# Gated linear attention with a channel-mix layer: low-rank weights staged through a bias tile, one scaling step moved from ScalarE to VectorE, and 96 unread products at the opening

## The chip, the cores and the metric

The kernel runs on all 8 cores of one Trainium2 chip. Each core works on its own sequence of 4096 tokens with 1024 features, and no core waits for another. The metric is the device time of one execution in microseconds, that of the slowest core. The profiler gives for each core a span (first to last instruction) and the clock that was granted to TensorE, which here has two levels, 1.2 and 2.4 GHz (0.50 and 1.00 in the rows).

## The reference

Per sequence, with 4 heads of 256 keys and 512 values:

```python
q, k, v = heads(x @ Wq) / 16, heads(x @ Wk), heads(x @ Wv)
gk = heads(log_sigmoid(x @ gk_w1 @ gk_w2 + gk_b2) / 16)      # low rank: 1024 -> 16 -> 1024
S = S * exp(g_t) + k_t (outer) v_t;   o_t = q_t @ S           # scan over the tokens
o = rms_norm(o) * g_norm_w * silu(x @ Wg)
x = layernorm(x + o @ Wo)
xr, xk = mixes of x and the token before it (mu_r, mu_k)
x = layernorm(x + sigmoid(xr @ W_r.T) * (square(relu(xk @ W_k.T)) @ W_v.T))
```

## The kernel before

Time is cut into 16 tiles of 256 tokens. In the first half of the program the attention runs over the tiles with `WV`, `WG`, `WQ`, `WK` resident in SBUF; in the second half the output projection `WO` and the channel mix run over the same tiles. The two halves overlap in the last attention tile (`LAST`), where the eight parts of the first output tile, two chunks of tokens by four, are woven between the scan steps. The order of every engine is written out by hand in one block per engine, with semaphores named by tables (`did`, `landed`, `at`). TensorE executes its block strictly as written.

**The opening.** All weights are loaded on GpSimd's DMA queue, which also casts them from fp32 to bf16. Its order is the first half of the transposed input tile 0 (`XB`, semaphore `xa`), four quarters of the first block of `WV` (`wv0` to `wv3`) with the second half of tile 0 (`x0`) after the first of them, then `GW1`, input tile 1 (`x1`), four copies of `gk_w2` into the rows 32n+1 to 32n+16 of `GW2`, and then the other blocks of `WV` (`wv4` to `wv6`), `WK`, `WQ`, `WG`. TensorE (line 628) runs the value products of tile 0 as the quarters land, then `z_product(0)` (line 493, the first low-rank factor), then the value products of tile 1, then `gate_part` (line 508, the second factor: `GW2` times `ZB`), `z_product(1)`, and from there the long sequence of `v_unit` (line 518), `k_unit` and `q_unit` (line 538). `ZB` is the bf16 copy that VectorE makes of the low-rank result (line 1066).

**The bias rows.** `gk_b2` is added by the same product: rows 0, 32 and 64 of `GW2` hold three bf16 pieces that sum to the fp32 bias. SyncE's queue loads the bias into rows 0, 32 and 64 of the fp32 tile `BROW`, VectorE casts it (`BHI`), subtracts, casts the rest (`BMI`), subtracts again, and copies the pieces into `GW2` (lines 1047 to 1058, semaphore `vb`). `BROW`, `BHI` and `BMI` lie in the memory of `V[1]`, so ScalarE's first copy into `V[1]` waits for the last of these steps.

**The scaling of WO.** `g_norm_w` is folded into `WO` in eight steps, each 128x2048 bf16: `scale_wo(n, r)` for half n and quarter r. VectorE does six (line 1167), the last one, (1, 1), in slot 0 of tile `LAST`. ScalarE does (1, 2) and (1, 3) in slots 0 and 1 (line 978, semaphore `awo`). Before slot 2 of that tile, TensorE waits for all of half 1 and goes on with `output_part` (line 602).

## Time and profile before

| | |
|---|---|
| median of 3 runs | 1446.36 us (1445.79 to 1578.3) |
| time of the profiled execution | 1445.21 us |
| its longest span (core 1) | 1443.6 us |
| spans of the 8 cores | 1439.8 to 1443.6 us |
| TensorE busy, core 1 | 1402.4 us, 97% |
| VectorE, ScalarE, GpSimd busy | 61%, 43%, 17% |
| mean granted TensorE clock | 0.993 to 0.995 |

The time of an execution is that of its slowest core, so it is 1.6 us above core 1's span. The rows quoted below are of core 1 unless the line above them says otherwise. Matmuls are pipelined: the time of one product in a row includes its way through the array, so the spacing of two starts is shorter than the duration. In a timeline, a row has the start and the length of a group of like instructions, what they are, their number, and in brackets how long the engine had been idle and what ended it. Groups of rows are referred to as [rows 1] and so on.

### The profile page before, as it was taken

To read this page: it belongs to the slowest core of one execution; us is meant where nothing else is said; L and a number is where in the kernel's file an instruction comes from. 1 tells how busy PE (TensorE), PEld (TensorE's weight loads), DVE (VectorE), ACT (ScalarE), POOL (GpSimd) and SP (SyncE) were. 2 spreads that over 40 slices of the span, in tenths; PEclk is the share of its full clock that TensorE was granted. 3 is DMA by queue.
4 is the path that set the end of the run, shared out by engine and by line. 5 is a ranking of instruction groups with operands and counts; after the bars stand their busy time and mean duration, and the time that the engine had idled before them with its cause. 6 is when DMAs were issued, how large, how long until landed. Compare 5 with 4: busy or idle time off the path is not lost.

```text
span 1443.6 us, 25799 instructions; the slowest of 8 cores (1439.8 to 1443.6 us)
## 1 busy us (share of the span) xinstructions
PE 1402.4 (97%) x8320; PEld 789.2 (55%) x8320; DVE 874.4 (61%) x1433; ACT 620.0 (43%) x979; POOL 238.4 (17%) x656
## 2 busy tenths in 40 slices
PE   4999999999999999999999999999999999999996
PEld 1655565565565565565556554555555555555553
DVE  2466676666667666667667674655555555565554
ACT  1536446446455455554654633333333333333332
POOL 3011111111111111111111112222222222222221
PEclk9999999999999999999999999999999999999998
DMA  9981143243134135144112199255545444444411
GB/s 140 173 126 43 28 78 63 50 73 67 45 67 74 37 67 81 30 67 81 38 30 52 38 242 248 65 117 118 117 122 119 103 105 108 103 103 103 103 44 59
DMA packets 158263, 127.26 MB, mean 88 GB/s; under 512 B 135283, under 2 KB 135539, under 8 KB 154806
## 3 DMA queue, kind: packets, MB, share of 16 engines
q1 hardware_dynamic: 151670, 93.90, 27.8%
q0 software_dynamic: 6464, 31.72, 14.6%
q8 instruction: 71, 1.16, 0.3%
q14 instruction: 58, 0.48, 0.1%
HBM read 90.73 MB, written 44.04 MB: 93 GB/s over the span
## 4 chain that ended last, share of the span: by engine, by line
PE 95%; DMA 2%; issue 1%; ACT 1%; POOL 1%; DVE 0%; DVEq 0%; ACTq 0%; POOLq 0%
PE PS L518 30%; PE PS L602 15%; PE PS L538 15%; PE PS L796 8%; PE PS L809 8%; PE PS L822 7%; PE PS L578 4%; PE PS L592 4%; PE PS L572 2%; DMA WV<-wv 2%; PE PS L508 1%; PE PS L560 1%; PE PS L493 0%; ACT WO L978 0%; ACT F L862 0%
## 5 line engine op out<-in xcount | busy, mean ns | idle before, releaser
L1142 DVE SCALAR_TENSOR_TENSOR U<-U,EAC,PS 128x512 f32<-128x512 f32 x240 | 168.6, 744 | 128.6 <-PE PS L592 128.6
L518 PE MATMUL PS<-WG,XB 128*128 128x512 bf16 x1024 | 241.7, 379 | 0.0
L518 PE MATMUL PS<-WV,XB 128*128 128x512 bf16 x992 | 228.0, 381 | 2.8 <-DMA WV<-wv 0.9
L602 PE MATMUL PS<-WO,OT 128*128 128x512 bf16 x1024 | 225.9, 380 | 2.8 <-ACT WO L978 2.8
L602 PEld LDWEIGHTS PS<-WO,OT 128*128 128x128 bf16 x1024 | 100.2, 98 | 124.2 <-issue 4.4
L518 PEld LDWEIGHTS PS<-WG,XB 128*128 128x128 bf16 x1024 | 99.0, 98 | 119.7 <-issue 2.7
L518 PEld LDWEIGHTS PS<-WV,XB 128*128 128x128 bf16 x992 | 96.3, 98 | 117.0 <-issue 8.0
L892 ACT ACTIVATE OG<-PS 128x512 bf16<-128x512 f32 x128 | 76.4, 597 | 168.0 <-PE PS L578 161.0
L407 POOL TENSOR_SCALAR MSQ<-SSQ 128x1 f32<-128x1 f32 x128 | 24.4, 190 | 745.5 <-ACT OG L892 745.4
L882 ACT ACTIVATE GR<-PS 128x512 bf16<-128x512 f32 x128 | 76.3, 597 | 138.2 <-PE PS L518 135.7
L1159 DVE SCALAR_TENSOR_TENSOR OG<-PS,RSD,GR 128x512 bf16<-128x512 f32 x128 | 96.0, 750 | 59.6 <-POOL RSD L410 56.1
L538 PE MATMUL PS<-XB,WK 128*128 128x256 bf16 x1024 | 118.8, 273 | 0.7 <-ACT V L875 0.7
L538 PE MATMUL PS<-XB,WQ 128*128 128x256 bf16 x1024 | 117.2, 273 | 0.0
L875 ACT CAST V<-PS 128x512 bf16<-128x512 f32 x128 | 74.6, 587 | 95.8 <-PE PS L518 88.8
L796 PE MATMUL PS<-XK,WKK 128*128 128x256 bf16 x1024 | 114.4, 273 | 0.0
L809 PE MATMUL PS<-WR,XR 128*128 128x512 bf16 x512 | 113.1, 379 | 0.0
L822 PE MATMUL PS<-WF,HH 128*128 128x512 bf16 x512 | 113.1, 379 | 0.0
L538 PEld LDWEIGHTS PS<-XB,WQ 128*128 128x128 bf16 x1024 | 100.1, 98 | 17.7
L538 PEld LDWEIGHTS PS<-XB,WK 128*128 128x128 bf16 x1024 | 99.5, 98 | 18.4 <-issue 1.1
L796 PEld LDWEIGHTS PS<-XK,WKK 128*128 128x128 bf16 x1024 | 100.1, 98 | 15.2 <-issue 0.4
L1151 DVE TENSOR_SCALAR SB<-U,EAC 128x512 bf16<-128x512 f32 x248 | 107.8, 477 | 0.0
L1008 ACT ACTIVATE RS<-XY 128x1024 f32<-128x1024 f32 x31 | 32.8, 1057 | 156.6 <-DVE XY L1275 137.0
(113 smaller groups left out, 1596.7 us busy)
## 6 DMA issues: line engine op xcount, KB each, us to landing
og<-OG SPq DMA_DIRECT2D x64, 256.0 KB, 2.7
XY<-x SPq DMA_DIRECT2D x16, 1024.0 KB, 6.0
out<-XY SPq DMA_DIRECT2D x31, 512.0 KB, 3.6
XB<-xt POOLq DMA_DIRECT2D x15, 512.0 KB, 6.8
WG<-wg POOLq DMA_DIRECT2D x4, 1024.0 KB, 71.8
wobf<-wo POOLq DMA_DIRECT2D x4, 1024.0 KB, 11.4
WO<-wobf SPq DMA_DIRECT2D x2, 2048.0 KB, 13.3
WV<-wv POOLq DMA_DIRECT2D x3, 1024.0 KB, 28.4
```

What stands on the lines that cost most here:

```text
L518: mm = t.matmul(bank(b), XB[i % 3][:, k * 256 + c * 128:k * 256 + c * 128 + 128], W[:, g * 4096 + k * 512:g * 4096 + (k + 1) * 512], start ...
L538: mm = t.matmul(bank(b, e * 256, e * 256 + 256), W[:, m * 1024 + k * 128:m * 1024 + (k + 1) * 128], XB[i % 3][:, k * 256:(k + 1) * 256], s ...
L602: mm = t.matmul(PS[:, b * 512 + n * 512:b * 512 + (n + 1) * 512], OT[j % 2][:, k * 256 + c * 128:k * 256 + c * 128 + 128], WO[:, n * 8192 ...
L796: mm = t.matmul(PS[:, b * 512 + e * 256:b * 512 + (e + 1) * 256], WKK[:, m * 1024 + k * 128:m * 1024 + (k + 1) * 128], XK[j % 2][:, k * 25 ...
L809: mm = t.matmul(PS[:, b * 512 + n * 512:b * 512 + (n + 1) * 512], XR[j % 2][:, k * 256 + c * 128:k * 256 + c * 128 + 128], WR[:, n * 4096 ...
L822: mm = t.matmul(PS[:, b * 512 + n * 512:b * 512 + (n + 1) * 512], HH[j % 2][:, k * 256 + c * 128:k * 256 + c * 128 + 128], WF[:, n * 4096 ...
L875: a.copy(V[i % 2][:, c * 2048 + g * 512:c * 2048 + (g + 1) * 512], bank(place.get(("v", i, c, g), 0))).then_inc(*did("av", i, c, g))
L882: a.activation(gr(i, c, h), bank(place.get(("g", i, c, h), 0)), AF.Silu).then_inc(*did("ag", i, c, h))
L892: a.activation(og(i, c, h), bank(place.get(("o", i, c, h), 0)), AF.Square, accum_out=SSQ[:, k:k + 1]).then_inc(*did("asq", i, c, h))
L1142: v.scalar_tensor_tensor(us, us, EAC[pi % 3][:, m * 2 + pc:m * 2 + pc + 1], bank(DB[e]), ALU.mult, ALU.add).then_inc(*did("vst", i, c, h, e))
L1151: v.tensor_scalar(SB[:, m * 512:(m + 1) * 512], U[:, m * 512:(m + 1) * 512], EAC[i % 3][:, m * 2 + c:m * 2 + c + 1], None, ALU.mult).then_ ...
L1159: v.scalar_tensor_tensor(og(i, c, h), bank(place.get(("o", i, c, h), 0)), RSD[:, k:k + 1], gr(i, c, h), ALU.mult, ALU.mult).then_inc(*did( ...
```

## The change

On GpSimd's queue, tile 0 is loaded in one piece, the first block of `WV` in two halves rather than four quarters, tile 1 ahead of `GW1`, and the four loads into `GW2` are gone. SyncE's queue loads `gk_w2` four times in fp32 into `BROW`, beside the bias rows, and one VectorE cast of the whole of `BROW` makes `GW2`. `z_product(0)` stands after the products of tile 1. `idle_products` are products of 128x256 into an unused half of the bank `SC`: 72 of the zeroed tile `ZB` at the start, 12 of `XB[0]` behind the wait for `x1`, and 12 ahead of the wait for `wv4`. VectorE zeroes `ZB` first. `scale_wo(1, 2)` moves from ScalarE's slot 0 to VectorE's slot 1, and ScalarE does (1, 3) in slot 0.

```diff
@@ SyncE
+            s.wait_ge(*at("vi", 0))
             for r in (0, 32, 64):
-                s.wait_ge(*at("vi", 0))
                 s.dma_start(out=BROW[r:r + 1, :], in_=b2_d[:, :]).then_inc(*landed("brow", r))
+            for n in range(4):
+                s.dma_start(out=BROW[32 * n + 1:32 * n + 17, :], in_=gw2_d[:, :]).then_inc(*landed("brow", "w", n))
@@ GpSimd
-                g.dma_start(out=WV[:, n * 1024:(n + 1) * 1024],
-                            in_=wv_d[0, :, n * 1024:(n + 1) * 1024]).then_inc(*landed("wv%d" % n, 0))
-
-            g.dma_start(out=XB[0][:, 0:1024], in_=xt_d[0, :, 0:1024]).then_inc(*landed("xa", 0))
+                g.dma_start(out=WV[:, n * 2048:(n + 1) * 2048],
+                            in_=wv_d[0, :, n * 2048:(n + 1) * 2048]).then_inc(*landed("wv%d" % n, 0))
+
+            load_xt(0)
             load_v(0)
-            g.dma_start(out=XB[0][:, 1024:2048], in_=xt_d[0, :, 1024:2048]).then_inc(*landed("x0", 0))
-            for n in range(1, 4):
-                load_v(n)
+            load_v(1)
+            load_xt(1)
             g.dma_start(out=GW1[:, :], in_=gw1_d[:, :]).then_inc(*landed("gw1", 0))
-            load_xt(1)
-            g.wait_ge(*at("vi", 1))
-            for n in range(4):
-                g.dma_start(out=GW2[32 * n + 1:32 * n + 17, :], in_=gw2_d[:, :]).then_inc(*landed("gw2", n))
@@ TensorE
+            def idle_products(count, tile=ZB):
+
+                for _ in range(count):
+                    t.matmul(bank(SC, 256, 512), tile[:, 0:128], tile[:, 0:256], start=True, stop=True)
+
+            t.wait_ge(*at("vwarm", 0))
+            idle_products(72)
...
-                    if tile == 0:
-                        if kp == 0:
-                            t.wait_ge(*at("xa", 0))
-                        if kp == 2:
-                            t.wait_ge(*at("x0", 0))
-                        t.wait_ge(*at("wv%d" % kp, 0))
-                    elif kp == 0:
-                        z_product(0)
-                        t.wait_ge(*at("x1", 1))
+                    if kp == 0:
+                        t.wait_ge(*at("x%d" % tile, tile))
+                    if tile == 1 and kp == 0:
+                        idle_products(12, XB[0])
+                    if tile == 0 and kp % 2 == 0:
+                        t.wait_ge(*at("wv%d" % (kp // 2), 0))
...
+            z_product(0)
             for p in range(3):
                 gate_part(0, p)
             z_product(1)
+            idle_products(12, XB[0])
             t.wait_ge(*at("wv4", 0))
...
-                    t.wait_ge(*at("vwo", 1, 1))
+                    t.wait_ge(*at("vwo", 1, 2))
                     t.wait_ge(*at("awo", 3))
@@ ScalarE
-                if n < 2:
-                    if n == 0:
-                        a.wait_ge(*at("wo1", 0))
-                    ap = WO[:, 8192:16384].rearrange("p (q r f) -> p q r f", q=4, r=4)[:, :, 2 + n, :]
-                    a.activation(ap, ap, AF.Identity, scale=gnw[2 + n]).then_inc(*did("awo", 2 + n))
+                if n == 0:
+                    a.wait_ge(*at("wo1", 0))
+                    ap = WO[:, 8192:16384].rearrange("p (q r f) -> p q r f", q=4, r=4)[:, :, 3, :]
+                    a.activation(ap, ap, AF.Identity, scale=gnw[3]).then_inc(*did("awo", 3))
@@ VectorE
+            v.memset(ZB[:, :], 0.0).then_inc(*did("vwarm", 0))
             v.memset(BROW[:, :], 0.0).then_inc(*did("vi", 0))
-            v.memset(GW2[:, :], 0.0).then_inc(*did("vi", 1))
...
-            v.wait_ge(*at("brow", 64))
-            v.tensor_copy(BHI[:, :], BROW[:, :]).then_inc(*did("vb", 0))
+            v.wait_ge(*at("brow", "w", 3))
+            v.tensor_copy(GW2[:, :], BROW[:, :]).then_inc(*did("vb", 0))
...
-                if n == 0:
-                    scale_wo(1, 1)
+                if n < 2:
+                    scale_wo(1, 1 + n)
```

The opening of TensorE's program before. `XB_59` and `XB_60` are input tiles 0 and 1, `GW_68` is `GW1`, `GW_69` is `GW2`:

```order
L628 MATMUL PS<-WV,XB_59 128x512 x16
L493 MATMUL PS<-XB_59,GW_68 32x256 x8
L628 MATMUL PS<-WV,XB_60 128x512 x16
L508 MATMUL PS<-ZB,GW_69 128x256 x6
L493 MATMUL PS<-XB_60,GW_68 32x256 x8
L518 MATMUL PS<-WV,XB_59 128x512 x8
```

The same stretch of TensorE's program with the change:

```order
L607 MATMUL PS<-ZB 128x256 x72
L627 MATMUL PS<-WV,XB_59 128x512 x16
L607 MATMUL PS<-XB_59 128x256 x12
L627 MATMUL PS<-WV,XB_60 128x512 x16
L489 MATMUL PS<-XB_59,GW_68 32x256 x8
L503 MATMUL PS<-ZB,GW_69 128x256 x6
L489 MATMUL PS<-XB_60,GW_68 32x256 x8
L607 MATMUL PS<-XB_59 128x256 x12
L513 MATMUL PS<-WV,XB_59 128x512 x8
```

The first low-rank product of tile 0 has moved behind tile 1's value products, and three groups of unread products are new.

VectorE's program in slots 0 to 2 of the last attention tile before. `PM_67` is the masked score tile of the second chunk of tokens:

```order
L1167 TENSOR_SCALAR WO<-WO,COLS 128x4x512
L1120 TENSOR_TENSOR PM_67<-PS,MASK 128x512
L1142 SCALAR_TENSOR_TENSOR U<-U,EAC_76,PS 128x512 x2
L1159 SCALAR_TENSOR_TENSOR OG_63<-PS,RSD,GR 128x512
L1151 TENSOR_SCALAR SB<-U,EAC_74 128x512 x2
L1142 SCALAR_TENSOR_TENSOR U<-U,EAC_76,PS 128x512 x2
```

The same place of VectorE's program with the change:

```order
L1165 TENSOR_SCALAR WO<-WO,COLS 128x4x512
L1118 TENSOR_TENSOR PM_67<-PS,MASK 128x512
L1140 SCALAR_TENSOR_TENSOR U<-U,EAC_76,PS 128x512 x2
L1157 SCALAR_TENSOR_TENSOR OG_63<-PS,RSD,GR 128x512
L1149 TENSOR_SCALAR SB<-U,EAC_74 128x512 x2
L1165 TENSOR_SCALAR WO<-WO,COLS 128x4x512
L1140 SCALAR_TENSOR_TENSOR U<-U,EAC_76,PS 128x512 x2
```

One more scaling of `WO` stands behind the state casts of slot 1; ScalarE's program has one fewer.

## Rows read from the trace of the kernel before

**Rows 1.** The cores' spans and mean granted clock, three of the eight.

```profile
core 0: 1439.8 us, clock 0.995
core 1: 1443.6 us, clock 0.994
...
core 4: 1443.2 us, clock 0.994
```

**Rows 2.** TensorE's waits over the whole span: in total, times, longest.

```profile
PE PS L628 <- DMA WV<-wv: 12.9, 2, 9.7
PE PS L628 <- DMA XB<-xt: 3.7, 1, 3.7
PE PS L602 <- ACT WO L978: 2.8, 1, 2.8
PE PS L508 <- DVE ZB L1066: 2.1, 1, 2.1
```

**Rows 3.** TensorE's timeline at the opening; the last row is of core 0.

```profile
9.73 1.86 PE L628 MATMUL PS<-WV,XB 128*128 128x512 bf16 x4 [9.73 <-DMA WV<-wv]
14.74 4.45 PE L628 MATMUL PS<-WV,XB 128*128 128x512 bf16 x12 [3.15 <-DMA WV<-wv]
19.13 0.40 PE L493 MATMUL PS<-XB,GW 128*32 128x256 bf16 x8
23.23 3.61 PE L628 MATMUL PS<-WV,XB 128*128 128x512 bf16 x16 [3.69 <-DMA XB<-xt]
28.99 0.81 PE L508 MATMUL PS<-ZB,GW 128*128 128x256 bf16 x6 [2.15 <-DVE ZB L1066]
...
31.05 3.25 PE L518 MATMUL PS<-WV,XB 128*128 128x512 bf16 x8 [0.92 <-DMA WV<-wv]
...
23.43 5.26 PE L628 MATMUL PS<-WV,XB 128*128 128x512 bf16 x16 [2.78 <-DMA XB<-xt]
```

**Rows 4.** The first key products in TensorE's timeline, of cores 0, 1 and 4.

```profile
53.30 6.93 PE L538 MATMUL PS<-XB,WK 128*128 128x256 bf16 x62 [0.66 <-ACT V L875]
...
55.36 4.85 PE L538 MATMUL PS<-XB,WK 128*128 128x256 bf16 x43 [0.66 <-ACT V L875]
...
54.92 5.29 PE L538 MATMUL PS<-XB,WK 128*128 128x256 bf16 x47 [0.66 <-ACT V L875]
```

**Rows 5.** The scaling of WO: TensorE on cores 1 and 0, then ScalarE and VectorE.

```profile
863.65 3.00 PE L602 MATMUL PS<-WO,OT 128*128 128x512 bf16 x8 [2.78 <-ACT WO L978]
...
861.58 1.89 PE L602 MATMUL PS<-WO,OT 128*128 128x512 bf16 x8 [2.78 <-ACT WO L978]
...
861.51 2.00 ACT L978 ACTIVATE WO<-WO,COLS 128x2048 bf16<-128x2048 bf16 x1
...
858.24 0.75 DVE L1167 TENSOR_SCALAR WO<-WO,COLS 128x2048 bf16<-128x2048 bf16 x1
...
861.48 0.87 DVE L1151 TENSOR_SCALAR SB<-U,EAC 128x512 bf16<-128x512 f32 x2
```

**Rows 6.** Busy time and granted clock (PEclk) by stretch, cores 0 and 1.

```profile
859.00:868.00 9.00, 6.42 (x30) 2.95 (x31) 4.23 (x8) 3.72 (x5) 0.74 (x2) 1.00 1.01 347
...
859.00:868.00 9.00, 6.22 (x22) 2.37 (x21) 3.35 (x6) 3.01 (x5) 0.74 (x2) 0.81 1.14 257
```

**Rows 7.** The same view, core 1; the last two columns are DMA share and GB/s.

```profile
16.00:24.00 8.00, 4.23 (x22) 1.40 (x21) 0.00 (x0) 2.36 (x3) 0.00 (x0) 1.00 1.05 154
...
31.05:55.36 24.31, 23.66 (x106) 10.80 (x107) 6.51 (x7) 15.61 (x24) 0.00 (x0) 0.93 1.03 173
```

**Rows 8.** VectorE's wait for the bias rows, and weight loads from issue to landing.

```profile
DVE BHI L1047 <- DMA BROW<-b: 5.8, 1, 5.8
...
WV<-wv POOLq DMA_DIRECT2D x3, 1024.0 KB, 28.4
WK<-wk POOLq DMA_DIRECT2D x2, 1024.0 KB, 42.6
```

**Rows 9.** GpSimd's timeline: it issues the four loads into GW2.

```profile
5.95 2.02 POOL L390 DMA_DIRECT2D GW<-gw x4
```

More of the change, by code:

```diff
@@ L75 @@
     "au", "aln", "aea", "aep", "aem", "av", "akt", "ag", "asq", "ayq", "ayb", "arl", "asg", "afq", "awo",
-    "vi", "vb", "vz", "vcs", "vk", "vq", "vm", "vst", "vsb", "vgt", "vwo",
+    "vi", "vwarm", "vb", "vz", "vcs", "vk", "vq", "vm", "vst", "vsb", "vgt", "vwo",
     "vr", "vy", "vcol", "vdf", "vxr", "vxk", "vh", "vf", "vf2", "vo", "vfs",
@@ L178, in build @@
         BROW = sb("BROW", 1024, F32, o_v[1])
-        BHI = sb("BHI", 1024, BF16, o_v[1] + 4096)
         BMI = sb("BMI", 1024, BF16, o_v[1] + 6144)
@@ L501, in gate_product @@
                     if i == 0:
-                        t.wait_ge(*at("gw2", 3))
                         t.wait_ge(*at("vb", 5))
@@ L1045, in _ @@
             v.memset(RST[:, 0:512:128], 0.0).then_inc(*did("vi", 3))
-            v.wait_ge(*at("brow", 64))
-            v.tensor_copy(BHI[:, :], BROW[:, :]).then_inc(*did("vb", 0))
+            v.wait_ge(*at("brow", "w", 3))
+            v.tensor_copy(GW2[:, :], BROW[:, :]).then_inc(*did("vb", 0))
             v.wait_ge(*at("vb", 0))
-            v.tensor_tensor(BROW[:, :], BROW[:, :], BHI[:, :], ALU.subtract).then_inc(*did("vb", 1))
+            v.tensor_tensor(BROW[:, :], BROW[:, :], GW2[:, :], ALU.subtract).then_inc(*did("vb", 1))
             v.wait_ge(*at("vb", 1))
-            v.wait_ge(*at("gw2", 3))
             v.tensor_copy(BMI[:, :], BROW[:, :]).then_inc(*did("vb", 2))
-            v.tensor_copy(GW2[0:1, :], BHI[0:1, :])
             v.wait_ge(*at("vb", 2))
```

4 rows, old and new, of the table SEMS are left out of this document.

## The prediction

> **What bounds the kernel now.** I read the waits of TensorE first. The engine is busy for 97% of the span, and what it waits for is one short list [rows 2]: 16.6 us for the first loads, 2.8 us for the scaling of WO, 2.1 us for `ZB`. The other entries are below 1 us each. So the program is TensorE's own work with a ragged opening and one hole in the middle, and the change touches just these two places. Only the opening's end and that hole can move the end of the program.
>
> The second view is the start of the key products on each core [rows 4], beside the spans [rows 1]. Core 0 starts them at 53.30 and spans 1439.8, which leaves 1386.5 us behind them. Core 1 has 1443.6 - 55.36 = 1388.2, core 4 has 1443.2 - 54.92 = 1388.3. The part behind the key products is thus one of two constants, 1.7 us apart, and the third view tells which. In the stretch around the WO wait, core 0 kept a granted clock of 1.00 and core 1 shows 0.81 [rows 6]. Both waited the same 2.78 us, and the eight products behind the wait took 1.89 us on core 0 and 3.00 us on core 1 [rows 5]. Six of the eight cores look like core 1 (0.81), two like core 0. A fall of the clock to 1.2 GHz behind that wait costs 1.7 us.
>
> The opening is the fourth view [rows 3]. The first four products start at 9.73 and take 1.86 us, which is 0.41 us from start to start, against 0.216 us for the sixteen at 23.23. The former are at 1.2 GHz, the latter at 2.4. On core 0 the same sixteen took 5.26 us instead of 3.61: there the clock had fallen in the wait for `x1`, at a price of 1.65 us. That is so on six of the eight cores, with 5.0 to 6.1 us. Core 1 lost it later, at 31.05, where eight products took 3.25 us instead of 1.89, for 1.4 us. Between 31.05 and 55.36 nothing but TensorE's own work and 0.66 us for ScalarE stands on the path. DMA engines are busy throughout (share 1.03, 173 GB/s) [rows 7], but ahead of the need: the middle one of the three late `WV` loads lands 28.4 us after an issue near 8.5, at 36.9, and is wanted after 32 value products, near 38. The two `WK` loads (mean 42.6 us, issued from 9.5) are there around 52, and the first is wanted at 55 [rows 8]. The number to forecast is therefore when the line 518 products begin, 31.05 on core 1.
>
> **What the change does to the opening.** There are two contenders for that moment, the landing of `wv4` and TensorE's own chain from `x1`.
>
> - The loads. What is ahead of `x1` on GpSimd's queue loses `GW1` (64 KB written, 0.4 us at the 154 GB/s of [rows 7]). The same bytes in larger pieces should move at a rate between that 154 and the 173 of the 4096-column loads. For the 1.5 MB ahead of `x1` that is 0 to 1.1 us earlier, and I take 0.9 since the piece doubles. Against this, the four loads of `gk_w2` are now queued in the first 5 us and run ahead of the data that TensorE wants first. They read the same 64 KB each, but write fp32, 256 KB in all. That is 0 to 1.7 us at 154 GB/s; I take 0.75, the time of the 128 KB that they wrote before, since what they read is unchanged. The sum is -0.55 us: `x1` at 22.7 rather than 23.23, bounds 21.7 and 24.5. For `wv4` only the piece size counts, and it lands at about 30.2.
> - Four loads fewer on GpSimd save 2.02 us of its issue time [rows 9]. I cost this at nothing, since the engines are full and the queue is issued long before it is drained.
> - In their turn the bias rows took from about 3.4 to 9.8 to arrive [rows 8]. With four loads more behind them I expect `BROW` complete at 12 to 16, and then VectorE's five steps. `GW2` is wanted near 28, ten microseconds and more behind that, so this wait goes entirely.
> - The 72 products. A 256-column product takes 0.108 us from start to start at 2.4 GHz (six in 0.81 [rows 3]), and 0.21 at 1.2. They begin near 2 us. If the clock rises within the first third of them, they end at about 12, and at 15.3 us later, near 17.3, if it never rises. The first data are needed at 14.7 (1 MB: tile 0 and half of the first `WV` block, which is where the second quarter stood before). So they cost nothing in the first case. Tile 0's sixteen products then run at 0.216 us, but they have to wait for `wv1` near 18 and finish near 19.7, where they finished at 19.1 before. The wait for `x1` covers that.
> - Behind `x1`: 12 unread products (12 x 0.108 = 1.3 us), which stand behind a wait that is already over and lie on the path. Then 16 x 0.216 = 3.45, `z_product(0)` 0.25, the copy to `ZB` with its handovers 0.9, six gate products 0.65, `z_product(1)` 0.25, and 12 more unread ones, 1.3. Together 8.1 us, so TensorE asks for `wv4` at 22.7 + 8.1 = 30.8, later than its landing. The unread products cost up to 2.6 us there, of which 2.0 are exposed. What is late next without them is `wv4`, at 30.2.
>
> That is with a steady clock, and line 518 then starts at 30.8 instead of 31.05. But TensorE now idles from 19.7 to 22.7 ahead of `x1`, about as long as on core 0 before (2.78 us), and the 72 products are long over by then. I expect the clock to fall there on three or four cores, fewer than the six of before, because the first data no longer find it low. The price is the 1.65 us of above, now paid in the chain behind `x1`, on the path, since `wv4` has landed: line 518 at 32.5. Before, the same price was partly hidden by the wait for `wv4` (0.92 us on core 1). From line 518 to the key products it took 22.6 us at a steady clock (30.7 to 53.30 on core 0), so these begin at 53.4 or at 55.1.
>
> A rule speaks against the move of the loads. The Trainium skill (Trainium Kernel Development and Optimization, Key Constraints) says that DMAs issued from SyncE, ScalarE and GpSimd run on the same 16 DMA engines and interleave, so that another queue saves no more than issue time. By it the move of `gk_w2` brings `x1` nothing and charges it the full 0.75 us. Were the queues apart, `x1` would land at 22.0 and the products at line 518 would start 0.7 us earlier. The 5.8 us wait for 4 KB rows in [rows 8] speaks for the rule.
>
> **What it does to the WO wait.** On ScalarE, step (1, 3) comes in slot 0, done by 857.4, and is out of the way. VectorE now ends last: state casts from 861.48, the second issue slot after them at 862.26, the scaling 0.75 (it was 0.75 at 858.24), end 863.0 [rows 5]. With a handover of 0.15 to 0.35 us TensorE goes on at 863.2 to 863.4 instead of 863.65. **The wait shrinks by 0.4 us, not by 2.8**, because VectorE reaches that step only after mask, state, gate and casts of slot 1. Behind it VectorE had been idle for several us, so nothing is pushed back. Whether the clock falls there is open: at 2.78 us six of eight cores lost it and two did not. A wait of about 2.4 should lose it on fewer, and I take two or three cores.
>
> **Sum.** Behind the key products 1386.5 - 0.4 = 1386.1 us remain, or 1387.8 with a fall at WO. A core with no fall spans 53.4 + 1386.1 = 1439.5; with one, in either place, 1441.2; with both, 1442.9. The slowest of eight decides. Core 4 began its key products at 54.92, 1.6 us after core 0, because its loads came later, and I take 1.3 us for the latest core. Among eight cores of which each fall takes two to four, one with a fall and rather late loads, or one with both, is likely: I take 1441.9 for the slowest, 1.7 us less than 1443.6. The profiled execution took 1445.21, 1.6 above its span, and the median is 1446.36, another 1.15 above. I carry both over: 1441.9 + 1.6 + 1.15 = 1444.65, **1444.6 us**.
>
> **Rivals.**
>
> 1. *The products bring a larger gain.* `x1` lands at 21.7 (larger pieces give their full 1.1 us, the SyncE loads cost nothing), the wait ahead of it is too short for a fall, line 518 starts at 29.8, and no slow core loses its clock at WO. Span 29.8 + 22.6 + 1386.1 = 1438.5, and with 1.3 us for the latest core 1439.8: 1442.5 us. For it: 154 against 173 GB/s. Against it: the SyncE loads come first.
> 2. *It does not do what it says.* The 72 products of zeros never raise the clock, run for 15.3 us and end at 17.3. Tile 0 at 0.41 us a product ends at 23.9, 1.2 us past `x1`, and the chain of 8.1 us, at the clock that sixteen products in a row have by then earned, ends at 32.0. With 1.3 us for the latest core and half a fall at WO the span is 32.0 + 22.6 + 1386.1 + 1.3 + 0.8 = 1442.8: 1445.6 us. For it: no row here has a product of zeros. Against it: no row tells them from others.
> 3. *Nothing moves.* `x1` lands where it did (the SyncE loads eat what `GW1` and the pieces give), the clock still falls on most cores at WO. The unread products cost what the steadier clock gives: line 518 at 31.3 without a fall, and the slowest core, 1.3 later and with one, 31.3 + 1.3 + 22.6 + 1387.8 = 1443.0: 1445.8 us.
> 4. *Slower.* The mechanism is the placing of 12 products behind the wait for `x1`. If the clock falls in that wait and `x1` comes late, at 24.3, they and tile 1 run at 1.2 GHz at first, and the chain is 8.1 + 1.65 long: line 518 at 34.1. It decides from the point where TensorE's chain ends past 33.2 on a core that also loses its clock at WO: 34.1 + 22.6 + 1387.8 = 1444.5, 1447.3 us. For it: the clock fell in that wait on six cores. Against it: the wait becomes shorter than before on most, since tile 0 ends later than it did and `x1` comes sooner.
>
> **Chances.** Forecast, within 1 us of 1444.6: 0.42; rival 1: 0.13; rival 2: 0.1; rival 3: 0.2; rival 4: 0.15. The range from 1442.0 to 1447.0 holds all but the outer halves of rivals 1 and 4. All cases lie within 2% of the time before (29 us), which is about what a measurement of this kernel can tell from no change: same 0.97, faster 0.01, slower 0.02.
>
> **What would show it.** Right: line 518 starting at 30 to 31.5, or near 32.5 on cores whose clock fell behind `x1`, with no DMA named in the idle time before it; products of tile 0 spaced 0.216 us; the wait for WO put down to VectorE rather than ScalarE, 2.3 to 2.5 us; 1386.1 or 1387.8 us behind the first key product. Wrong: `x1` after 24 on most cores, a wait for `GW2` or `BROW` at the gate products, a clock that stays at 1.2 GHz through tile 0, or a WO wait that is gone.

## The result, and the profile after

| | before | after |
|---|---|---|
| median of the runs | 1445.94 us (10) | 1442.07 us (10) |
| ratio, with 95% interval | | 0.9972 (0.9963 to 0.9981) |
| profiled execution | 1445.21 us | 1442.55 us |
| its longest span | 1443.6 us (core 1) | 1441.0 us (core 3) |
| mean span of the 8 cores, profiled execution | 1441.8 us | 1439.1 us |
| mean start of line 518 (513 after), 8 cores | 31.16 us | 30.01 us |
| mean start of the first key products | 53.95 us | 52.59 us |

The kernel became 4.0 us faster by the ratio (1445.9 x 0.0028), against a forecast of 1.8. Since each time is that of the slowest of eight cores, which differs from run to run, the experiments are also read by the mean span of the eight cores, averaged over the runs: 1438.7 for this kernel, 3.1 below the mean of before's profiled execution. Runs in which a die was slowed, whatever the kernel, are left out of ratios and mean spans, but not of the medians (half of e4's eight runs were such, hence no median there).

How far to trust a difference: the mean span of one run scatters by 0.2 to 0.8 us (standard deviation), so the mean over 4 to 10 runs, less the one before, has a standard error of 0.2 to 0.3 us, and of 0.4 in d1 with its three runs. The kernel before has means of 1441.8 to 1442.45 us on three chips. For the changed kernel's -3.1 the kernel before has one execution with spans, so it is less sure than the others.

The cores' spans and mean granted clock answer to [rows 1]:

```profile
core 0: 1439.3 us, clock 0.994
...
core 3: 1441.0 us, clock 0.993
core 4: 1437.3 us, clock 0.997
```

TensorE's waits on core 3, the slowest, in total, times, longest. They answer to [rows 2]:

```profile
PE PS L627 <- DMA WV<-wv: 4.1, 2, 2.5
PE PS L597 <- DVE WO L1165: 2.4, 1, 2.4
PE PS L607 <- DVE ZB L1041: 1.6, 1, 1.6
PE PS L607 <- DMA XB<-xt: 0.9, 1, 0.9
PE PS L503 <- DVE ZB L1064: 0.9, 1, 0.9
```

The 16.6 us of waiting for first loads have become 5.0, but most of the difference is unread products: TensorE is busy, with nothing that counts. The WO wait is there, 0.4 us shorter, and names VectorE. The wait at the gate products is the bare copy of `ZB` (0.9; it was 2.1 on core 1 before), so `GW2` was in time.

TensorE's opening on core 4, start and length of each group, the idle time ahead and what ended it; the last row is the first key products. These answer to [rows 3] and [rows 4]:

```profile
1.60 9.89 PE L607 MATMUL PS<-ZB 128*128 128x256 bf16 x72 [1.60 <-DVE ZB L1041]
14.42 1.67 PE L627 MATMUL PS<-WV,XB 128*128 128x512 bf16 x7 [2.93 <-DMA WV<-wv]
...
17.30 1.89 PE L627 MATMUL PS<-WV,XB 128*128 128x512 bf16 x8 [1.21 <-DMA WV<-wv]
...
20.81 1.47 PE L607 MATMUL PS<-XB 128*128 128x256 bf16 x12 [1.63 <-DMA XB<-xt]
22.12 3.62 PE L627 MATMUL PS<-WV,XB 128*128 128x512 bf16 x16
25.67 0.40 PE L489 MATMUL PS<-XB,GW 128*32 128x256 bf16 x8
27.00 0.82 PE L503 MATMUL PS<-ZB,GW 128*128 128x256 bf16 x6 [0.93 <-DVE ZB L1064]
...
28.08 1.48 PE L607 MATMUL PS<-XB 128*128 128x256 bf16 x12
29.62 1.67 PE L513 MATMUL PS<-WV,XB 128*128 128x512 bf16 x7
...
52.03 5.18 PE L533 MATMUL PS<-XB,WK 128*128 128x256 bf16 x46 [0.66 <-ACT V L876]
```

Core 4 kept its clock at 2.4 GHz through the opening: sixteen products in 3.62 us. `x1` ended its wait at 20.8; before, that was at 24.0 on this core and at 23.2 on core 1. From there the chain up to line 513 is 8.6 us with nothing of a DMA in it (a row that shows seven products where the program has eight lacks the first one; here it began near 29.4). `wv4` landed at 27.4 in the mean of the cores (30.9 before), and nobody waits for it. Core 3 is the other case: its granted clock was 1.2 GHz from 18.5 us, 1.3 us behind the end of its second wait for `WV`, to 25.3 us. Its sixteen products took 4.76:

```profile
20.51 2.72 PE L607 MATMUL PS<-XB 128*128 128x256 bf16 x12 [0.94 <-DMA XB<-xt]
23.02 4.76 PE L627 MATMUL PS<-WV,XB 128*128 128x512 bf16 x16
...
31.44 1.89 PE L513 MATMUL PS<-WV,XB 128*128 128x512 bf16 x8
...
54.07 3.11 PE L533 MATMUL PS<-XB,WK 128*128 128x256 bf16 x27 [0.66 <-ACT V L876]
...
861.61 3.54 PE L597 MATMUL PS<-WO,OT 128*128 128x512 bf16 x8 [2.40 <-DVE WO L1165]
```

The last row answers to [rows 5]: eight products behind the WO wait at 1.2 GHz, 3.54 us against the 1.89 of a core that kept its clock. Six of eight cores fell there, as many as before. On VectorE of core 4 the scaling stands where the forecast put it, last behind the state casts of slot 1:

```profile
857.79 0.87 DVE L1149 TENSOR_SCALAR SB<-U,EAC 128x512 bf16<-128x512 f32 x2
858.58 0.75 DVE L1165 TENSOR_SCALAR WO<-WO,COLS 128x2048 bf16<-128x2048 bf16 x1
```

**The sum in the two traces.** The mean span fell by 2.62 us. Of that, 1.15 is ahead of line 513, 0.21 between it and the key products (core 1 before lost its clock there, no core does after), and 1.26 behind them (1387.81 to 1386.55 in the mean; as six cores lose their clock at WO in either, the falls do not enter). The 1.26 us lie in three places, the same on every core to 0.1 us:

- 0.4 at the wait for WO.
- 0.35 at one masked score tile near 297 us. Before, TensorE waits there for VectorE's mask step; after, it does not. Core 0, before and after; the products behind the wait start 2.13 and 1.78 us after the group ahead of them:

```profile
295.45 1.91 PE L538 MATMUL PS<-XB,WK 128*128 128x256 bf16 x16
297.58 0.38 PE L572 MATMUL PS<-V,PM 128*128 128x512 bf16 x1 [0.22 <-DVE PM L1120]
...
294.47 1.91 PE L533 MATMUL PS<-XB,WK 128*128 128x256 bf16 x16
296.25 0.38 PE L567 MATMUL PS<-V,PM 128*128 128x512 bf16 x1
```

- 0.54 at the program's end, behind VectorE's last step. When the last store has landed, GpSimd executes one DRAIN, and every engine waits for it. Its length in ns (minimum, median, maximum of one instruction) for the kernel before, b2 and the changed kernel:

```profile
L116 POOLq DRAIN  x1: 3981/3981/3981, 1435.6 to 1435.6; - x1
...
L116 POOLq DRAIN  x1: 3736/3736/3736, 1433.6 to 1433.6; - x1
...
L116 POOLq DRAIN  x1: 3409/3409/3409, 1435.7 to 1435.7; - x1
```

It follows the number of DMAs that GpSimd issued in the program, wherever they stood: 48 in the kernel before and in b1 (3.98 us), 45 in b2 and e2 (3.74), 44 in e1 (3.66), 41 in the changed kernel (3.41), 40 in d1 (3.33). That is 0.08 us each, the same on all eight cores.

### The profile page after: what moved, and what is told of

Same layout as the page of the kernel before. It is cut to its first block, busy times and chain, and to the rows that moved or that the text cites. A ratio compares the mean times of both kernels' runs of the same rounds, so it can differ in the third digit from the quotient of the medians.

```text
span 1441.0 us, 25980 instructions; the slowest of 8 cores (1437.3 to 1441.0 us)
## 1 busy us (share of the span) xinstructions
PE 1413.0 (98%) x8416; PEld 799.5 (55%) x8416; DVE 874.0 (61%) x1433; ACT 618.0 (43%) x978; POOL 234.0 (16%) x649
## 3 DMA queue, kind: packets, MB, share of 16 engines
q0 software_dynamic: 5904, 31.59, 14.6%
## 4 chain that ended last, share of the span: by engine, by line
PE 96%; DMA 1%; issue 1%; DVE 1%; ACT 1%; POOL 0%; DVEq 0%; ACTq 0%; POOLq 0%
PE PS L513 30%; PE PS L533 16%; PE PS L597 15%; PE PS L797 8%; PE PS L810 8%; PE PS L823 7%; PE PS L573 4%; PE PS L587 4%; PE PS L567 2%; DMA XB<-xt 1%; PE PS L503 1%; PE PS L555 1%; PE PS L489 0%; PE PS L627 0%; PE PS L607 0%
## 6 DMA issues: line engine op xcount, KB each, us to landing
WV<-wv POOLq DMA_DIRECT2D x3, 1024.0 KB, 27.4
```

## The experiments

Each difference below is that of the mean span of the eight cores, against the kernel before on the same chip (1441.8 in e1 to e4, 1442.1 in b1, b2, c1, c2, 1442.45 in d1 to d4). The one to compare with is the changed kernel's -3.1. For the landings there is a measure of chance: six kernels have the changed kernel's loads to the letter (it, e3, e4, d2, d4, c1), and the mean landing of their `x1` lies between 20.3 and 21.1.

**e1: the changed kernel with the small pieces of before.**

```diff
-            load_xt(0)
-            load_v(0)
-            load_v(1)
+            half_x(0)
+            quarter_v(0)
+            half_x(1)
+            for n in range(1, 4):
+                quarter_v(n)
             load_xt(1)
```

> The changed kernel with one thing undone: tile 0 and the first block of WV are loaded in six pieces of 1024 columns again, in the order of before, with the same waits on TensorE. Theory A (the larger pieces are what brings the input tile 1 and the third load of WV 2 to 3 us sooner): the wait for x1 ends near 23 instead of 20.5 to 21.8, the first v_unit product starts near 31.5 instead of 29.2 to 31.4, and the mean span of the eight cores rises from 1439.1 by about 2 us. Theory B (the place of the gk_w2 and GW1 loads does it, the pieces are worth the 0.9 us that the prediction gave them): x1 by 22, mean span up by 1 us or less.

Measured: 1445.1 us, ratio 0.9992 (0.9982 to 1.0002), mean span -0.2. `x1` landed at 23.8 instead of 20.8 (mean of eight), and line 519 (the same products) began at 32.5 in the mean instead of 30.0. TensorE's timeline of core 2:

```profile
16.71 3.42 PE L633 MATMUL PS<-WV,XB 128*128 128x512 bf16 x8 [4.85 <-DMA WV<-wv]
...
24.21 1.47 PE L613 MATMUL PS<-XB 128*128 128x256 bf16 x12 [1.74 <-DMA XB<-xt]
...
32.80 1.89 PE L519 MATMUL PS<-WV,XB 128*128 128x512 bf16 x8
```

The same bytes in 1024-column pieces take 3 us longer to the end of `x1` (2.6 to 3.5 against the six kernels). Without the larger pieces the change is worth nothing that can be measured.

**b2: the kernel before with the larger pieces alone.** The other direction of e1.

```diff
-                g.dma_start(out=WV[:, n * 1024:(n + 1) * 1024],
-                            in_=wv_d[0, :, n * 1024:(n + 1) * 1024])
+                g.dma_start(out=WV[:, n * 2048:(n + 1) * 2048],
+                            in_=wv_d[0, :, n * 2048:(n + 1) * 2048])
```

> The kernel before, with only the sizes of the first loads changed: tile 0 in one piece and the first block of WV in two, 2048 columns each, in the same place of GpSimd's queue, GW1 still ahead of tile 1 and the loads of gk_w2 still behind it. Theory A (the pieces are worth 3 us to x1, and the early SyncE loads take 1.6 us back): x1 lands at 19.5 to 20.5 in place of 23.3 (mean of the cores), wv4 near 27.5, the first v_unit product starts at 27.5 to 29, and the mean span falls by 2 to 3.5 us to 1438.5 to 1440. Theory B (the pieces help only together with the move of gk_w2 and GW1): mean span down by less than 1 us.

Measured: 1443.9 us, ratio 0.9981 (0.9971 to 0.9991), mean span -2.6. `x1` landed at 20.2, `wv4` at 27.6, and the line 516 products began at 27.9 in the mean, 3.3 us before they did in the kernel before. Part of it was given back in this execution: three cores lost the clock at line 516 (eight products in 3.2 to 3.5 us), and all eight lost it at WO. Core 3:

```profile
21.03 3.61 PE L625 MATMUL PS<-WV,XB 128*128 128x512 bf16 x16 [0.52 <-DMA XB<-xt]
...
28.31 1.89 PE L516 MATMUL PS<-WV,XB 128*128 128x512 bf16 x8 [1.10 <-DMA WV<-wv]
```

So the pieces bring 2.6 alone and 2.9 within the change; 0.24 of either is the DRAIN, by three DMAs fewer. About half of the gain in `x1` is made in the first microseconds. The windows of the stretch 4 to 8 us show it (columns as in [rows 6] and [rows 7]; the last two are DMA share and GB/s). Before, core 1; with the small pieces put back (e1), core 1; before with larger pieces (b2), core 4; after, core 4:

```profile
4.00:8.00 4.00, 0.00 (x0) 0.00 (x0) 0.06 (x1) 0.00 (x0) 4.00 (x9) 1.00 0.95 104
```

```profile
4.00:8.00 4.00, 4.00 (x36) 3.45 (x35) 0.00 (x0) 0.00 (x0) 4.00 (x8) 1.00 0.87 75
```

```profile
4.00:8.00 4.00, 0.00 (x0) 0.00 (x0) 0.06 (x1) 0.00 (x0) 4.00 (x9) 1.00 0.96 137
```

```profile
4.00:8.00 4.00, 4.00 (x32) 3.31 (x31) 0.00 (x0) 0.00 (x0) 4.00 (x8) 1.00 1.01 172
```

The engines are busy nine tenths of the time in all four. What they move in it, in the mean of the eight cores, is 87 GB/s before (75 to 104) and 86 in e1 (75 to 97), against 143 in b2 (123 to 158) and 155 after (138 to 172). From 8 to 12 us the small pieces are no slower: 159 before, 147 in b2. The single DMA packets say the same: one of 2048 bytes took 240 ns (median) from 4 to 8 us and 173 ns from 8 to 12 in the kernel before, one of 4096 bytes 326 and 331 ns in b2.

The 3.1 us between the two `x1` are two things, as far as the bytes tell (2.7 of them). By 8 us the kernel before had moved 0.45 MB and b2 0.63: the 0.18 MB are 1.2 us at 154 GB/s. And when `x1` had landed, the kernel before had moved 2.65 MB in all and b2 2.42, though what `x1` needs is the same: the other 0.23 MB, 1.5 us, belong to loads that nobody wanted yet. With small pieces more of the later loads is moved before an earlier one is complete.

**e2: the `gk_w2` loads back on GpSimd's queue, behind `GW1`, still in fp32 into `BROW`.**

```diff
@@ SyncE
-            for n in range(4):
-                s.dma_start(out=BROW[32 * n + 1:32 * n + 17, :], in_=gw2_d[:, :]).then_inc(*landed("brow", "w", n))
@@ GpSimd, behind GW1
+            for n in range(4):
+                g.dma_start(out=BROW[32 * n + 1:32 * n + 17, :], in_=gw2_d[:, :]).then_inc(*landed("brow2", "w", n))
```

> The changed kernel, but the four loads of gk_w2 into BROW are issued on GpSimd's queue behind GW1, not on SyncE's queue. Theory A (pieces): x1 changes by no more than the 0.75 us that the prediction charged to the early loads, so it ends at 20.5 to 21.3, and wv4 lands 0.5 to 1 us later; mean span within 0.7 us of 1439.1. Theory B (the other queue frees GpSimd's queue, and that is where the time came from): wv4 passes TensorE's chain again, the first v_unit product waits for a DMA, and the mean span rises by 1.5 us or more. Either way the gate products may wait for VectorE, whose steps on BROW start only after the loads have landed, at about 22.

Measured: 1442.45 us, ratio 0.9981 (0.997 to 0.9992), mean span -2.2. `x1` landed at 19.2 instead of 20.8: the loads on SyncE's queue had charged it 1.6 us (1.1 to 1.9 against the six kernels), twice the 0.75 of the forecast. But `BROW` was now complete at 21.0 instead of 15.4, VectorE's five steps came late, and the gate products waited 2.3 to 3.3 us. Core 5:

```profile
18.22 1.47 PE L608 MATMUL PS<-XB 128*128 128x256 bf16 x12 [1.39 <-DMA XB<-xt]
...
26.76 1.44 PE L504 MATMUL PS<-ZB,GW 128*128 128x256 bf16 x6 [3.28 <-DVE ZB L1066]
```

Six products at 1.44 us instead of 0.82 say that the clock had fallen; it fell in that wait or up to 2 us behind it on six cores. The changed kernel, with the loads on SyncE's queue, is faster by 0.9 us. The late `BROW` is not the only reason: the wait at the score tile near 297 us is there again (0.35 us, on every core), and the DRAIN is 0.33 us longer. At WO only one core of the eight lost its clock in this execution.

**e3: no unread products.**

```diff
-            t.wait_ge(*at("vwarm", 0))
-            idle_products(72)
...
-                    if tile == 1 and kp == 0:
-                        idle_products(12, XB[0])
...
-            idle_products(12, XB[0])
             t.wait_ge(*at("wv4", 0))
```

> The changed kernel without any of the 96 unread products. Theory A (their 24 behind the waits lie on TensorE's path, and the data come sooner anyway): the chain from the end of the wait for x1 to the first v_unit product shrinks from 8.6 to 6.0 us at full clock, and wv4 (landing 27 to 28) becomes the bound. But tile 0 runs at 1.2 GHz again and the clock falls in the wait for x1 on half the cores or more, at 1.65 us each. Mean span 1438.0 to 1439.5, the slowest core no better than 1440.5. Theory B (the unread products are what made the kernel faster): mean span up by 1.5 us or more, close to 1441.

Measured: 1439.94 us, ratio 0.9955 (0.9939 to 0.9971), mean span -5.8, so **the 96 unread products cost 2.7 us** (four runs; 2.5 by the ratios, whose intervals overlap). Cores 2 and 0:

```profile
13.80 3.57 PE L623 MATMUL PS<-WV,XB 128*128 128x512 bf16 x8 [13.80 <-DMA WV<-wv]
17.85 1.89 PE L623 MATMUL PS<-WV,XB 128*128 128x512 bf16 x8 [0.48 <-DMA WV<-wv]
...
27.55 3.30 PE L513 MATMUL PS<-WV,XB 128*128 128x512 bf16 x8 [1.02 <-DMA WV<-wv]
...
13.36 9.88 PE L623 MATMUL PS<-WV,XB 128*128 128x512 bf16 x32 [13.36 <-DMA WV<-wv]
```

The first eight products run at 1.2 GHz (3.57 us), and that costs nothing, since the next piece of `WV` lands after they end, 0.2 to 1.0 us on seven cores (on core 0 they run on without a wait). They raise the clock themselves: the next eight take 1.89 on core 2, and up to 2.7 on others. Being slow also fills the waits in which the clock fell after the change; here it fell in the opening on core 2 alone, at 27.9.

**e4: the 72 products at the start alone.**

```diff
-                    if tile == 1 and kp == 0:
-                        idle_products(12, XB[0])
...
-            idle_products(12, XB[0])
```

> The changed kernel with the 72 products at the start and without the two groups of 12. Theory A: it starts the first v_unit product at wv4's landing, 27 to 28.4, in place of 29.2 to 31.4, and the mean span falls by 1.3 to 2 us, to 1437.1 to 1437.8. Theory B (the groups of 12 pay for themselves by keeping the clock): the clock falls to 0.50 between 20 and 31 on more cores than the six of eight that show it at some point there now, and the mean span stays within 0.5 us of 1439.1 or rises.

Measured: ratio 0.9968 (0.9954 to 0.9981), mean span -4.8. Against e3 the 72 products cost 1.0 us (four runs each). Core 4 shows the way: they run to 11.4, the first data find 2.4 GHz, TensorE is done with them at once and waits 2.1 us, and 0.9 us behind that wait the granted clock falls, until 25.7 (the second eight take 2.68, the sixteen 5.56). It fell in the opening on four of the eight cores:

```profile
1.61 9.78 PE L607 MATMUL PS<-ZB 128*128 128x256 bf16 x72 [1.61 <-DVE ZB L1038]
13.95 1.89 PE L625 MATMUL PS<-WV,XB 128*128 128x512 bf16 x8 [2.57 <-DMA WV<-wv]
17.95 2.68 PE L625 MATMUL PS<-WV,XB 128*128 128x512 bf16 x8 [2.10 <-DMA WV<-wv]
21.74 5.56 PE L625 MATMUL PS<-WV,XB 128*128 128x512 bf16 x16 [1.11 <-DMA XB<-xt]
```

**d2: the two groups of 12 alone.** `t.wait_ge(*at("vwarm", 0))` and `idle_products(72)` are left out.

```diff
-            t.wait_ge(*at("vwarm", 0))
-            idle_products(72)
```

> The changed kernel with the two groups of 12 and without the 72 at the start. Measured so far as mean spans of the eight cores: all 96 1438.7, the 72 alone 1437.0, none 1436.0. Theory A (each group costs what it adds to the path, and the 72 cost about 1 us because TensorE then runs tile 0 at full clock, idles longer between the loads and loses its clock at 14 to 19 us): without the 72 the clock falls on at most two cores in the opening, and the mean span is 1437.3 to 1437.9, 1.3 to 1.9 us above the run with none. Theory B (the 72 pay if the twelves are there): mean span at or above 1438.7.

Measured: 1442.08 us, ratio 0.9969 (0.9956 to 0.9982), mean span -3.6, so the 24 products cost 2.2 us (their own time is 2 x 1.3). The clock fell on no core in the opening. The expectation gave its limits as absolute spans, and the kernel before is 0.65 us slower on this chip: 1438.9 us would be theory B's case by the letter, but as a difference it is 0.5 us below the changed kernel, between the two. With the twelves there the 72 cost 0.5 us, alone 1.0.

**d4: 96 products at the start, none later.** It asks whether a warm-up that lasts up to the first data keeps the clock.

```diff
-            idle_products(72)
+            idle_products(96)
```

> The kernel of e4_first_72_only with 96 in place of 72 products at the start. They end at 13.7 to 15.2 rather than 11.1 to 12.6, so TensorE hardly idles ahead of its first data (12.4 to 14.4), where it idled 0.7 to 2.3 us. Theory A (it is the idle time after the clock has risen that makes it fall, not the number of products): the clock falls on fewer cores than the four of eight in e4 but the idle time between the two halves of WV stays at 1 to 2 us; mean span 1436.0 to 1437.0. Theory B (the falls come from the two later waits alone, for wv1 and x1): as many falls at 17 to 22 as in e4, mean span 1437.0 or more. Under either, it is not below the 1436.0 of the run with no unread product.

Measured: 1441.24 us, ratio 0.9965 (0.995 to 0.9979), mean span -4.7, the same as with 72. The clock fell on five cores at 18 to 20 us and on two at 28, so it is lost in or behind the waits that follow the first data. Core 4:

```profile
27.94 3.19 PE L513 MATMUL PS<-WV,XB 128*128 128x512 bf16 x7 [1.01 <-ACT F L845]
```

**d3: `GW1` ahead of `x1`, as before.**

```diff
-            load_xt(1)
             g.dma_start(out=GW1[:, :], in_=gw1_d[:, :]).then_inc(*landed("gw1", 0))
+            load_xt(1)
```

> The changed kernel with GW1 loaded ahead of tile 1 again. Theory A (64 KB at the rate of the stretch, 0.4 us, more for its small rows of 256 columns): x1 lands 0.4 to 0.8 us later than 20.8 (mean of the cores), wv4 where it was (27.4), and the mean span rises by the same 0.4 to 0.8 us, to 1439.1 to 1439.5, since TensorE's chain from x1 is the path. Theory B (the order of these two is a larger part of the 2.5 us by which x1 came sooner): x1 1.2 us later or more.

Measured: 1443.9 us, ratio 0.9977 (0.9966 to 0.9988), mean span -2.8. `x1` landed 0.7 us later (21.5), 0.4 outside the range of the six kernels, and the move of `GW1` would be worth 0.3 us in the span. That is no more than a mean span can tell, so the order is shown to matter little and not by how much.

**b1: the kernel before with the WO move alone.**

```diff
-                if n < 2:
-                    if n == 0:
-                        a.wait_ge(*at("wo1", 0))
+                if n == 0:
+                    a.wait_ge(*at("wo1", 0))
...
-                if n == 0:
-                    scale_wo(1, 1)
+                if n < 2:
+                    scale_wo(1, 1 + n)
```

> The kernel before, with only the step of the scaling of WO moved: (1, 2) from ScalarE's slot 0 to VectorE's slot 1. Theory A (VectorE reaches the step late, and the wait is shortened by 0.4 us alone): the wait for WO is 2.3 to 2.6 us and put down to VectorE, what lies behind the first key product falls by 0.4 us on cores without a fall of the clock there, the fall still comes on several cores, and the mean span falls by 0.4 to 1 us from that of the kernel before (1442.0 as the mean of its eight profiled cores, 1443.6 the slowest). Theory B (a part of the gain that the opening does not show comes from here): mean span down by 1.5 us or more.

Measured: 1446.29 us, ratio 1.0002 (0.9992 to 1.0011), mean span -0.7. The wait is 2.40 us on the cores whose row is whole, instead of 2.78, and now names VectorE. Cores 2 and 4, whose rows lack the first of the eight products:

```profile
861.66 1.67 PE L602 MATMUL PS<-WO,OT 128*128 128x512 bf16 x7 [2.62 <-DVE WO L1166]
...
861.81 3.03 PE L602 MATMUL PS<-WO,OT 128*128 128x512 bf16 x7 [2.78 <-DVE WO L1166]
```

The wait itself gives 0.4 us, and the time of the slowest core shows no gain. The other 0.3 us of the mean may be the number of cores that lose their clock there: in this execution three did, six in the kernel before (a difference of three is 0.6 us in the mean of eight, at 1.7 us each). That is argued and not shown, as the falls are known for one execution of each kernel alone.

They have no order by the wait's length either. With 2.4 us they are one core of eight in e2, two in d2, three in b1 and e4, four in e1 and e3, six after the change, seven in d3 and d4; with 2.8 us six in the kernel before and eight in b2. Shortening this wait by 0.4 us does not decide who loses the clock.

**c1: no unread products, and both of VectorE's last scalings in slot 0.**

```diff
-                if n < 2:
-                    scale_wo(1, 1 + n)
+                if n == 0:
+                    scale_wo(1, 1)
+                    scale_wo(1, 2)
```

> The changed kernel without the 96 products, and with both of VectorE's last scaling steps, (1, 1) and (1, 2), in slot 0. Theory A (the hole at WO is only the lateness of VectorE's step): the wait for WO goes entirely, 2.4 us, with it every fall of the clock there (1.65 us on four of eight cores), and against the run without idle products (mean span 1436.0, median 1439.9) the mean span falls by 2.4 + 0.8 to 1432.8, the median to about 1436. Theory B (something else is late there, the state or the gate of slot 1): a wait of 1 us or more stays, named after VectorE's U or OG, and the gain is below 1.5 us.

Measured: 1439.0 us, ratio 0.9957 (0.994 to 0.9973), mean span -7.5, the lowest of all. The WO wait is gone on every core, and the clock fell nowhere, neither there nor in the opening. Core 0, with no idle time ahead of the line:

```profile
859.86 1.89 PE L597 MATMUL PS<-WO,OT 128*128 128x512 bf16 x8
```

But the gain over e3 is 1.7 us in the mean where 3.2 were expected, and in the slowest core the two can't be told apart (the intervals of the ratios are nearly the same). The rest came back as new waits. On core 6, TensorE and then VectorE:

```profile
896.85 7.15 PE L792 MATMUL PS<-XK,WKK 128*128 128x256 bf16 x64 [2.24 <-DVE XK L1247]
...
892.00 1.23 DVE L1241 TENSOR_TENSOR DF<-YT 128x2048 bf16<-128x2048 bf16 x1 [4.61 <-DMA YT<-YB]
```

TensorE gets to the channel mix earlier and stands there 2.2 us, because VectorE waits for the transposed rows `YT`, whose DMA does not come sooner.

**c2: c1 with the `gk_w2` loads held back until tile 0 and the first half of `WV` have landed.** An attempt to have both the 1.6 us of e2 and a timely `BROW`.

```diff
+            s.wait_ge(*at("x0", 0))
+            s.wait_ge(*at("wv0", 0))
             for n in range(4):
                 s.dma_start(out=BROW[32 * n + 1:32 * n + 17, :], in_=gw2_d[:, :]).then_inc(*landed("brow", "w", n))
```

> The same as c1_no_idle_wo_slot0, and SyncE issues the four loads of gk_w2 only after tile 0 and the first half of the WV block have landed. Theory A (the early SyncE loads cost the first data 1.6 us): the first value product starts at 11.5 to 12.7 in place of 13.1, x1 lands at 19 to 20 in place of 20.3, but wv4 lands where it did (the bytes ahead of it are the same), so the first v_unit product is bound by wv4 and the mean span changes by less than 0.7 us either way. Theory B (TensorE's chain from x1 still decides): it falls by 1 us or more.

Measured: 1442.78 us, ratio 0.9979 (0.9967 to 0.9991), mean span -3.85, so 3.7 us worse than c1. Both theories missed. `x1` landed at 20.5 in the mean, within the range of the six kernels, so it was spared nothing. And the 256 KB, asked for between 12.6 and 14.6, were there at 21.4 to 24.5 only. VectorE and TensorE of core 2:

```profile
24.64 0.69 DVE L1044 CAST GW<-BROW 128x1024 bf16<-128x1024 f32 x1 [21.35 <-DMA BROW<-gw]
```

```profile
30.79 1.44 PE L505 MATMUL PS<-ZB,GW 128*128 128x256 bf16 x6 [7.45 <-DVE ZB L1061]
```

The loads were not slowed by being late: in the changed kernel, asked for between 3.7 and 5.8 us, they landed at 14.1 to 17.1. They need about 10 us beside GpSimd's queue in either place, and there they stood early enough.

**d1: c1 with the first block of `WV` in one 4096-column piece.** Are larger pieces always better?

```diff
             load_v(0)
-            load_v(1)
...
-                    if tile == 0 and kp % 2 == 0:
-                        t.wait_ge(*at("wv%d" % (kp // 2), 0))
+                    if tile == 0 and kp == 0:
+                        t.wait_ge(*at("wv0", 0))
```

> c1_no_idle_wo_slot0 with the first block of WV in one piece of 4096 columns, and TensorE's tile 0 waiting for all of it. Theory A (larger pieces still move faster, and wv4's landing is the bound): wv4 lands 0.2 to 0.6 us sooner than 27.4, tile 0's products start near 16.5 at 1.2 GHz and cost nothing since x1 lands at 20.3 to 20.8, mean span 1434.0 to 1434.5 against 1434.6. Theory B (tile 0, now started 3 us later and at 1.2 GHz for 5 us, ends after x1 and becomes the path): tile 0 ends at 21.5 to 22.5, mean span up by 0.5 us or more.

Measured: 1439.73 us, ratio 0.995 (0.993 to 0.9969), mean span -6.8, 0.7 less gain than c1 (with three runs that is not clear of chance, and the ratios do not show it). `x1` did not come sooner (21.1 against 20.8), and tile 0 starts only when the whole block is there. Core 1:

```profile
18.22 9.57 PE L622 MATMUL PS<-WV,XB 128*128 128x512 bf16 x32 [18.22 <-DMA WV<-wv]
```

The step from 1024 to 2048 columns is worth 3 us in `x1`, and the one to 4096 nothing.

## Why the prediction missed, step by step

The direction was right, and the gain was more than twice the forecast. **The term that failed is the size of the larger pieces.** It was the difference of two byte rates later in the opening (154 and 173 GB/s), 0.9 us of at most 1.1 on 1.5 MB. e1 and b2 give 2.9 and 2.6 us in the end of the program, and 3.0 in the landing of `x1`. The rows that I took the rates from are those of a running queue at 16 us and later; the stretch from 4 to 8 us, where core 1 moved 104 GB/s, was in the same view and I didn't read it. Core 1's bytes of those 4 us would have taken 2.7 at its own later rate of 154 GB/s, which puts another 1.3 us of gain within the bounds. The rest, 0.23 MB of later loads that go ahead of the end of `x1` when the pieces are small, was in no term.

That the longest span was missed by no more than 0.9 us owes something to luck. The slowest core (3) is the case that the forecast put at 1442.9, a fall of the clock in either place; it came at 1441.0. `x1` was 2.2 us earlier than forecast and the chain behind it 1.2 longer, so line 513 was 1.1 us earlier; behind the key products it was 0.9 us less. The forecast had taken 1441.9 because it gave both falls to few cores; more falls at WO than forecast hid the greater part of the gain that it had missed. The other 1.7 of the 2.6 us between 1444.65 and the median of 1442.07 are the carry from span to median: the forecast took 1.6 and 1.15 us over from the kernel before, where the median was that of three runs; the changed kernel has 1.55 and -0.5.

- **The loads on SyncE's queue.** Forecast 0.75 us on `x1` (128 KB at 154 GB/s would be 0.83), bounds 0 and 1.7; e2 shows 1.6, near the upper bound, which is what 256 KB written in fp32 take. What they read is 256 KB as well, so this does not tell writing from reading. The rule cited from the Trainium skill (Trainium Kernel Development and Optimization, Key Constraints), that queues share the 16 DMA engines and interleave, gave the right sign, and this case's traces agree with it: 1.6 us on a load of another queue.
- **`GW1`.** Forecast 0.4 us; 0.7 in the landing (d3), 0.3 in the span, both near the scatter.
- **Issue time on GpSimd.** Costed at nothing, since the queue is issued long before it is drained. In the opening no run speaks against that, but each DMA fewer takes 0.08 us off the DRAIN at the end: 0.57 us for the seven.
- **Sum for `x1`.** Forecast -0.55, measured -2.5 (23.3 to 20.8): -3.0 for the pieces, -0.7 for `GW1`, +1.6 for SyncE's loads make -2.1. For `wv4` forecast -0.85, measured -3.4.
- **The chain behind `x1`.** Forecast 8.1 us, measured 8.6 at a steady clock; each handover between products and `ZB` was a little longer. The statement that it, and not `wv4`, would set line 513 is right, and so is the price of the unread products there: forecast 2.6 of which 2.0 exposed, measured 2.2 (d2).
- **The 72 products.** Forecast to end at 12 and to cost nothing; they end at 10.9 to 12.5, and cost 1.0 us (e4 against e3). The forecast expected the clock to fall in the wait for `x1`. The place was another: it fell between 14.6 and 18.5, in or right behind the two waits of tile 0, on six of eight cores. On most of them it was back before `x1`, and only cores 3 and 5 paid behind it, where I had put three or four cores. A fall behind `x1` was priced at 1.65 us; on core 3 the chain took 10.9 us against 8.6, 2.3 us more.
- **Line 513.** Forecast 30.8, or 32.5 with a fall; measured 29.2 to 30.0 on six cores, 30.6 and 31.4 on the two. Rival 1 had 29.8 and a program of 1442.5 us; it is what happened, by a larger gain from the pieces than even that rival gave them, minus a charge for SyncE's loads that it denied, and with the falls at WO that it denied too.
- **WO.** The wait was forecast to shrink by 0.4 us, to 2.3 to 2.5, and to name VectorE. It is 2.4, and does. But two or three falls were forecast, and six came. That a shorter wait loses the clock on fewer cores had no row for it, and the other runs show no such order (b1).
- **Behind the key products.** Forecast 1386.1 or 1387.8, measured 1385.2 to 1385.3 or 1386.9 to 1387.1. The 0.4 us at WO is as forecast; the 0.35 us at the score tile and the 0.54 us at the end were in no term. The DRAIN is explained by the count of GpSimd's DMAs. The wait at the score tile is there on every core of the four kernels that load `gk_w2` on GpSimd's queue (before, b1, b2, e2) and on none of the ten that load it on SyncE's. So it goes with that move; by what path is open.

What each part is worth, by the mean span: larger pieces 2.6 to 2.9, WO 0.7, `gk_w2` on SyncE rather than GpSimd 0.9 (0.7 of it at the score tile and in the DRAIN), order of `GW1` 0.3, unread products -2.7. These sum to 1.8 to 2.1 of the measured 3.1. 1.0 to 1.3 us stay unassigned. The moved `z_product(0)` is in it, which no run undoes alone, and the parts are not independent, since each shifts where the clock falls.

What is not settled is why small packets are slow in the stretch from 4 to 8 us, and not behind it. From 8 us on, a packet of 2048 bytes (173 ns) is 5% dearer by the byte than one of 4096 (331); from 4 to 8 us (240 against 326) it is 47%. The engines were busy at either rate, and GpSimd was issuing throughout the stretch in all four kernels. Nor is it settled why small pieces let more of the later loads go ahead.

## What to carry to other kernels

Price the first loads of a kernel by the rate of its own first microseconds, not by that of a queue in full flow: here (4 to 8 us) 75 to 104 GB/s in pieces of 1024 columns, 123 to 172 in pieces of 2048, and no earlier landing of `x1` from 4096. Before warming TensorE with unread products, see how long the first real ones wait for their data: if the next load ends after them even at 1.2 GHz (here 0.2 to 1.0 us after), the warm-up buys nothing, and it opens waits in which the clock falls again; the fastest kernels here (c1, d1, e3) have none. Count the DMAs of GpSimd's queue: each is 0.08 us at the program's end. A hole that is closed late in a program gives back only what lies between it and the next DMA that does not move: 1.7 of 3.2 us here.

## What the runs showed of the hardware that was not expected

- A granted clock of 2.4 GHz is lost in or behind a wait of 2.4 us on six of eight cores, and kept by two in the same execution; at the same place and with the same wait one core lost it in e2 and seven in d3, and with 2.8 us all eight in b2. The Trainium skill (TensorE: Matmul & The Clock Gate, Part 1) says that the idle clock is the throttled one and activity releases it. The traces agree: eight real products from cold took 3.57 us, and the next eight 1.89 (e3).
- Products of zeros raise the clock too: the 72 took 9.3 to 10.9 us, where at 1.2 GHz they would take 15.3, and the first of tile 0 behind them ran at 2.4 GHz (seven in 1.67 us).
- Four loads of 64 KB on SyncE's queue took about 10 us to land beside a full GpSimd queue, whether asked for from 3.7 us (landed at 14.1 to 17.1) or from 12.6 (21.4 to 24.5, c2).
- GpSimd's DRAIN at the end of the program lasts 3.98 us with 48 DMAs issued from it and 3.33 with 40, on every core, and the whole program waits for it.
